# Second attention: the values of four heads weighed in one stretch in every second slot

## The chip, the cores and the metric

The kernel runs on one core of a Trainium2 chip. The metric is the time of one execution on the device, in microseconds (us). A core has five engines that each work through their own instructions in order and wait for each other by semaphores: TensorE (PE in the rows, its weight loads PEld), VectorE (DVE), ScalarE (ACT), GpSimd (POOL) and SyncE (SP, which issues DMAs).

## What is computed

The kernel computes four residual steps over 64 sequences of 128 rows of 128 numbers: an attention over a context, a feed-forward step with a choice of experts, a second attention, and a quantised feed-forward step. The change lies in the second attention:

```python
x = layer_norm(x, ln_m_g, ln_m_b)           # the context, 77 rows
lat = layer_norm(latents, ln_l_g, ln_l_b)   # the 128 rows of the sequence
q = lat @ Wq                                # 16 heads of 64
kv_input = jnp.concatenate([x, lat], axis=1)    # 205 rows
k, v = jnp.split(kv_input @ Wkv, 2, axis=-1)
dots = jnp.einsum('bhid,bhjd->bhij', q, k) * scale
attn = jax.nn.softmax(dots, axis=-1)
out = jnp.einsum('bhij,bhjd->bhid', attn, v)
return out.reshape(b, m, heads * dim_head) @ Wout
```

## The kernel before

The second attention is `attention1` (line 1016). It takes the 64 sequences (batches) one by one, in a software pipeline: `pipelined_wide` calls `step(late, n, t, p)`, in which n is the batch in work, `late` the one before it, whose last steps are done meanwhile, and t the one after it, which is being prepared. A step is cut into eight slots; slot s belongs to heads 2s and 2s + 1. Every engine has a `step` of its own, and its order of work is the order in which that function calls things.

TensorE's slot s does, in this order: `scores` of slot s (six products of 206 columns, L47 to L49 with `a_kv` and `a_g`); `turn_probs` of the slot three before (four transposes, L1306); `weigh` of the slot five before (L1317), which multiplies the turned probabilities with the values; in slot 1 `turn_rows` of the next batch (L1344, L1345); in odd slots `values` (three products of 512 columns, L47 to L49 with `wv`); in slots 0, 2 and 4 `queries` for the next chunk of four heads (L1336); in slot 6 `queries` of the next batch's first chunk, and then `project` of the batch before (L1352). `lagging` (line 1080) turns a lag into batch and slot: what doesn't fit into the batch is done in the following step's first slots, for `late`.

`weigh` writes 64 columns of the array at a time: the two heads of a slot stand side by side in the array's columns, and each goes over two blocks of rows (128 and 77). The four calls of `matmul` are eight products in the trace, and eight weight loads of 64 columns. All heads' results go into one PSUM bank, NUM, four slots to a half.

The way of a slot's heads through the engines: VectorE takes the maximum (`keep_max`, L1134), ScalarE the exponential with its sum (`exponential`, L1222), VectorE the reciprocal (`invert`, L1140, called one slot later and ahead of that slot's maximum), GpSimd scales (L1118), TensorE turns (`turn_probs`, three slots later), and the turned probabilities are copied from PSUM to one of four buffers by `keep_probs`: on ScalarE (L1230) for slots 1, 4 and 6, on VectorE (L1146) for the others (`BY_ACT`, line 1073). `kept` (line 1075) is TensorE's wait for that copy. `keep_probs` itself waits until the buffer's former content, four slots older, has been weighed (`av_done`).

The way of the queries: `queries` fills one PSUM bank with 512 columns, ScalarE rounds them (`high_queries`, L1250, the first thing in an odd slot), VectorE subtracts the rounded part (`low_queries`, L1175, in an odd slot after `invert` and ahead of `keep_max`), and the scores of the following even slot wait for that (`g_lo_ready`).

ScalarE also copies the values out of PSUM (`keep_values`, L1244, even slots, ahead of the exponential) and the outputs (`keep_outputs`, L1236, at the end of slots 0 and 4, once the half's four slots are weighed). SyncE loads a context and parks a finished batch per step (L1099, L1095).

Of the kernel before, what the change touches and what calls it, by code (L numbers as in the profile page):

```python
# [32 lines left out]
P = 128  # L33
# [5 lines left out]
def wait(eng, sem, value):  # L39

    if not isinstance(value, int) or value > 0:
        eng.wait_ge(sem, value)


def three_products(pe, out, a, b, start, stop):

    pe.matmul(out, a[0], b[0], start=start, stop=False)  # L47
    pe.matmul(out, a[0], b[1], start=False, stop=False)  # L48
    return pe.matmul(out, a[1], b[0], start=False, stop=stop)  # L49
# [31 lines left out]
def pipelined_wide(eng, n, step):  # L81


    step(None, 0, 1, 0)
    step(0, 1, 2, 1)
    if n > 4:
        with eng.Fori(1, n // 2 - 1) as i:
            step(2 * i - 1, 2 * i, 2 * i + 1, 0)
            step(2 * i, 2 * i + 1, 2 * i + 2, 1)
    step(n - 3, n - 2, n - 1, 0)  # L90
    step(n - 2, n - 1, None, 1)
    step(n - 1, None, None, 0)
# [923 lines left out]
def attention1(nc, dram, T, bank):  # L1016
# [8 lines left out]
    BLOCKS = ((0, P), (P, S))  # L1025
    J = P + S
    with ExitStack() as stack:
# [9 lines left out]
        v = core.sb("a1_v", [P, 2, 2, 16, 64], F32)  # L1037
# [4 lines left out]
        turnedP = core.sb("a1_turned_probs", [P, 4, 2, 2, P], F32)  # L1042
# [23 lines left out]
        av_done = core.sem("a1_av_done")  # L1066
# [5 lines left out]
        TURN, GB, VB, SCORES, PT, NUM = bank[0], bank[1], bank[2], bank[3:5], bank[5:7], bank[7]  # L1072
        BY_ACT = (1, 4, 6)

        def kept(eng, m, s):

            mine = [k for k in range(8) if (k in BY_ACT) == (s in BY_ACT)]
            wait(eng, kept_by_act if s in BY_ACT else kept_by_dve, len(mine) * m + mine.index(s) + 1)

        def lagging(late, n, s, lag, f):  # L1080

            m, k = (n, s - lag) if s >= lag else (late, s - lag + 8)
            if m is not None:
                f(m, k)
# [3 lines left out]
        @block.sync  # L1088
        def _(sp):
            sp.dma_start(ctx[:, 0, :], dram["ctx"][0]).then_inc(ctx_in[0], 16)  # L1090
            sp.dma_start(ctx[:, 1, :], dram["ctx"][1]).then_inc(ctx_in[1], 16)
            def park(b):

                sp.wait_ge(x_ready, b + 1)
                sp.dma_start(dram["x_parked"][b], T["x"][:, b, :]).then_inc(parked, 16)  # L1095

            def load(b, k):
                sp.wait_ge(cn_ready, b - 1)
                sp.dma_start(ctx[:, k, :], dram["ctx"][b]).then_inc(ctx_in[k], 16)  # L1099

            load(2, 0)
            load(3, 1)
            with sp.Fori(2, NB // 2) as pair:
                for k in range(2):
                    load(2 * pair + k, k)
                    park(2 * pair + k - 4)
            for b in range(NB - 4, NB):
                park(b)
            sp.wait_ge(parked, 16 * NB)
# [171 lines left out]
        @block.tensor  # L1281
        def _(pe):
            pe.wait_ge(zeroed, 1)

            def scores(n, s, p):

                pe.wait_ge(g_lo_ready, 4 * n + s // 2 + 1)
                if s == 0:
                    pe.wait_ge(kv_lo_ready, n + 1)
                wait(pe, exp_done, 8 * n + s - 1)  # L1290
                for i in range(2):
                    h = slice((2 * s + i) * P, (2 * s + i + 1) * P)
                    mm = three_products(pe, SCORES[s % 2][:, 256 * i:256 * i + J + 1], (g_hi[:, h], g_lo[:, h]),
                                        (kv_hi[:, p, :], kv_lo[:, p, :]), True, True)
                mm.then_inc(scores_done, 1)

            def turn_probs(m, s):

                pe.wait_ge(scaled, 8 * m + s + 1)
                if s >= 2:  # L1300
                    kept(pe, m, s - 2)
                else:
                    kept(pe, m - 1, s + 6)
                for k, (at, rows) in enumerate(BLOCKS):
                    for i in range(2):
                        mm = pe.transpose(PT[s % 2][0:rows, (2 * k + i) * P:(2 * k + i + 1) * P], probs[:, s % 4, i, at:at + rows], T["ident"][:, :])  # L1306
                mm.then_inc(probs_turned, 1)

            def weigh(m, s, p):

                kept(pe, m, s)
                if s % 4 == 0:
                    pe.wait_ge(v_kept, 4 * m + 2 + s // 2)
                    wait(pe, oT_ready, 2 * m + s // 4)
                for k, (_, rows) in enumerate(BLOCKS):
                    for e in range(2):
                        mm = pe.matmul(NUM[64 * e:64 * e + 64, (s % 4) * P:(s % 4 + 1) * P], v[0:rows, p, k, 2 * s + e, :],  # L1317
                                       turnedP[0:rows, s % 4, k, e, :], start=(k == 0), stop=(k == 1))
                mm.then_inc(av_done, 1)

            def values(n, j, p):

                half, k = divmod(j, 2)
                at, rows = BLOCKS[k]
                pe.wait_ge(kv_lo_ready, n + 1)
                wait(pe, v_kept, 4 * n + j)
                w = slice(512 * half, 512 * half + 512)
                three_products(pe, VB[0:rows, :], (kv_hi[:, p, at:at + rows], kv_lo[:, p, at:at + rows]),
                               (T["wv"][0][:, w], T["wv"][1][:, w]), True, True).then_inc(v_done, 1)

            def queries(n, c, p):
                if c == 0:
                    pe.wait_ge(kv_ready, 2 * n + 2)
                wait(pe, g_lo_ready, 4 * n + c)
                for i in range(4):
                    mm = pe.matmul(GB[:, i * P:(i + 1) * P], T["m"][:, 4 * c + i, :], kv[:, p, 0:P], start=True, stop=True)  # L1336
                mm.then_inc(g_done, 1)

            def turn_rows(t):
                pe.wait_ge(xn_ready, t + 1)  # L1340
                pe.wait_ge(cn_ready, t + 1)
                wait(pe, kv_ready, 2 * t)
                wait(pe, x_ready, t - 2)
                pe.transpose(TURN[:, 0:P], xn[:, :], T["ident"][:, :])  # L1344
                pe.transpose(TURN[:, P:J], cn[:, :], T["ident"][0:S, 0:S]).then_inc(turned, 1)  # L1345

            def project(b, t):
                pe.wait_ge(oT_ready, 2 * b + 2)
                if t is not None:
                    pe.wait_ge(kv_ready, 2 * t + 2)  # L1350
                for k in range(8):
                    mm = pe.matmul(TURN[:, 384:512], oT[:, k, :], T["w_out1"][:, k, :], start=(k == 0), stop=(k == 7))  # L1352
                mm.then_inc(y_done, 1)

            def step(late, n, t, p):
                q = 1 - p
                for s in range(8):
                    if n is not None:
                        scores(n, s, p)
                    lagging(late, n, s, 3, turn_probs)  # L1360
                    lagging(late, n, s, 5, lambda m, k: weigh(m, k, p if s >= 5 else q))
                    if s == 1 and t is not None:
                        turn_rows(t)
                    if n is not None and s % 2:
                        values(n, s // 2, p)
                    if n is not None and s % 2 == 0 and s < 6:
                        queries(n, s // 2 + 1, p)
                    if s == 6 and t is not None:
                        queries(t, 0, q)
                    if s == 6 and late is not None:  # L1370
                        project(late, t)
            for k in range(2):
                pe.matmul(PT[k][:, :], kv[:, 0, 0:P], kv[:, :, :], start=True, stop=True)
            turn_rows(0)
            queries(0, 0, 0)
            pipelined_wide(pe, NB, step)


# [662 lines left out]
```

## Time and profile before

| | us |
|---|---|
| median of 3 runs | 2770.57 (2767.05 to 2772.23) |
| the profiled execution | 2770.69 |
| its span, first to last instruction | 2768.9 |
| second attention in it, about | 829 to 2327 |

The profile is of one execution. Its page gives the busy time of each engine; the table by stretches gives the same for a part of the span; the order in time lists instructions with their start, their duration, the engine and line, what is written and read, and in brackets the idle time of the engine just before and what ended it. "issue" means that no other engine's work is seen to have ended it. A weight load (PEld) can start while earlier products still run, so the starts of loads show the pace of TensorE.

### The profile page before, as it was taken

To read this page: it belongs to the slowest core of one execution; us is meant where nothing else is said; L and a number is where in the kernel's file an instruction comes from. 1 tells how busy PE (TensorE), PEld (TensorE's weight loads), DVE (VectorE), ACT (ScalarE), POOL (GpSimd) and SP (SyncE) were. 2 spreads that over 40 slices of the span, in tenths; PEclk is the share of its full clock that TensorE was granted. 3 is DMA by queue.
4 is the path that set the end of the run, shared out by engine and by line. 5 is a ranking of instruction groups with operands and counts; after the bars stand their busy time and mean duration, and the time that the engine had idled before them with its cause. 6 is when DMAs were issued, how large, how long until landed. Compare 5 with 4: busy or idle time off the path is not lost. (4 is left out here: it accounts for less than half of the span.)

```text
span 2768.9 us, 65564 instructions
## 1 busy us (share of the span) xinstructions
PE 2405.1 (87%) x20653; PEld 1987.6 (72%) x20653; DVE 1879.5 (68%) x4424; ACT 1510.2 (55%) x4207; POOL 882.5 (32%) x977
## 2 busy tenths in 40 slices
PE   1899998599989999999999999999999995766506
PEld 1677776477768888888888888888888885544406
DVE  4788885877765555555555555555555553979986
ACT  1566665222225666666666666666666663336676
POOL 0677776100002333332232233332232232324400
PEclk9999997699999999999999999999999998987758
DMA  4000000000000000000000000000000000000004
GB/s 132 15 14 14 13 13 2 0 1 0 0 2 4 5 5 5 5 5 5 5 5 5 5 5 5 5 5 5 5 5 5 5 4 4 0 0 0 0 0 121
DMA packets 54485, 29.64 MB, mean 11 GB/s; under 512 B 12529, under 2 KB 51954, under 8 KB 54434
## 3 DMA queue, kind: packets, MB, share of 16 engines
q1 hardware_dynamic: 49024, 25.02, 3.3%
q10 hardware_dynamic: 5410, 4.00, 0.6%
q8 instruction: 26, 0.43, 0.1%
q14 instruction: 25, 0.20, 0.0%
HBM read 20.61 MB, written 8.39 MB: 10 GB/s over the span
## 5 line engine op out<-in xcount | busy, mean ns | idle before, releaser
L1118 POOL TENSOR_TENSOR a_probs<-a_probs,a_rden 128x410 f32<-128x410 f32 x512 | 445.4, 870 | 1048.6 <-DVE a_rden L1140 1048.6
L1222 ACT ACTIVATE a_probs<-bank,a_negmax 128x205 f32<-128x205 f32 x1024 | 432.5, 427 | 499.6 <-DVE a_negmax L1134 491.4
L1134 DVE TENSOR_REDUCE a_negmax<-bank 128x2 f32<-128x410 f32 x512 | 297.4, 581 | 128.2 <-PE bank L49 120.4
L1175 DVE TENSOR_TENSOR a_g_lo<-bank,a_g_hi 128x512 fp32r<-128x512 f32 x256 | 177.1, 692 | 286.9 <-ACT a_g_hi L1250 226.4
L1317 PE MATMUL bank<-a_turned_probs,a_v 128*64 128x128 f32 (+1 forms) x4096 | 337.4, 285 | 0.2 <-ACT a_oT L1236 0.2
L1306 PE MATMUL bank<-ident,a_probs 128*128 128x128 f32 (+1 forms) x2048 | 307.9, 273 | 0.0
L1336 PE MATMUL bank<-a_kv,wq_wk 128*128 128x128 f32 x2048 | 298.1, 289 | 0.8 <-DVE a_kv L1163 0.8
L47 PE MATMUL bank<-a_kv_hi,a_g_hi 128*128 128x206 f32 x1024 | 294.4, 288 | 2.0 <-DVE a_g_lo L1175 2.0
L49 PE MATMUL bank<-a_kv_hi,a_g_lo 128*128 128x206 f32 x1024 | 282.5, 276 | 0.0
L48 PE MATMUL bank<-a_kv_lo,a_g_hi 128*128 128x206 f32 x1024 | 281.8, 275 | 0.0
L1336 PEld LDWEIGHTS bank<-a_kv,wq_wk 128*128 128x128 f32 x2048 | 249.4, 192 | 44.5 <-issue 43.4
L1317 PEld LDWEIGHTS bank<-a_turned_probs,a_v 128*64 128x64 f32 (+1 forms) x4096 | 213.9, 136 | 82.1 <-issue 82.1
L1306 PEld LDWEIGHTS bank<-ident,a_probs 128*128 128x128 f32 (+1 forms) x2048 | 226.1, 144 | 0.5 <-issue 0.2
L1146 DVE COPY a_turned_probs<-bank 128x512 f32<-128x512 f32 x320 | 218.6, 683 | 2.5 <-PE bank L1306 2.5
L1140 DVE RECIPROCAL a_rden<-a_den 128x2 f32<-128x2 f32 x512 | 84.4, 165 | 186.1 <-ACT a_probs L1222 184.0
L47 PEld LDWEIGHTS bank<-a_kv_hi,a_g_hi 128*128 128x128 f32 x1024 | 195.9, 191 | 19.7 <-DVE a_g_lo L1175 3.2
L48 PEld LDWEIGHTS bank<-a_kv_lo,a_g_hi 128*128 128x128 f32 x1024 | 195.9, 191 | 11.4
L1222 ACT ACTIVATION_READ_ACCUMULATOR a_probs<-bank,a_negmax 128x1 f32 x1024 | 200.4, 196 | 0.0
L49 PEld LDWEIGHTS bank<-a_kv_hi,a_g_lo 128*128 128x128 f32 x1024 | 196.7, 192 | 0.0
L1250 ACT CAST a_g_hi<-bank 128x512 fp32r<-128x512 f32 x256 | 151.9, 594 | 77.1 <-PE bank L1336 71.9
L534 ACT COPY a_turned_probs<-bank 77x512 f32<-77x512 f32 x256 | 135.8, 582 | 87.9 <-PE bank L597 87.9
L414 POOL TENSOR_TENSOR a_probs<-a_probs,a_rden 128x616 f32<-128x616 f32 x128 | 154.5, 1226 | 41.3 <-DVE a_rden L471 41.2
(279 smaller groups left out, 5207.8 us busy)
## 6 DMA issues: line engine op xcount, KB each, us to landing
a_ctx<-in_ctx SPq DMA_DIRECT2D x128, 38.5 KB
x_parked<-x SPq DMA_DIRECT2D x64, 64.0 KB, 1.6
x<-x_parked SPq DMA_DIRECT2D x16, 256.0 KB, 2.9
out_x<-x SPq DMA_DIRECT2D x16, 256.0 KB, 2.4
a_mask<-in_mask SPq DMA_DIRECT2D x16, 154.0 KB, 2.5
gate_up_raw<-in_gate_up ACTq DMA_DIRECT2D x1, 768.0 KB
blockstart<-in_blockstart ACTq DMA_DIRECT2D x1, 512.0 KB
wq_by_dim<-in_wq ACTq DMA_DIRECT2D x1, 512.0 KB
```

Source lines behind the costliest of these rows:

```text
L47: pe.matmul(out, a[0], b[0], start=start, stop=False)
L48: pe.matmul(out, a[0], b[1], start=False, stop=False)
L49: return pe.matmul(out, a[1], b[0], start=False, stop=stop)
L414: nc.gpsimd.tensor_tensor(probs[:, p, h, :], probs[:, p, h, :], rden[:, h].unsqueeze(2).to_broadcast([P, 8, S]), ALU.mult).then_inc(scaled, 1)
L1118: nc.gpsimd.tensor_tensor(probs[:, s % 4, :, :], probs[:, s % 4, :, :], rden[:, 2 * s:2 * s + 2].unsqueeze(2).to_broadcast([P, 2, J]), ALU ...
L1134: nc.vector.tensor_reduce(negmax[:, 2 * s:2 * s + 2], SCORES[s % 2][:, :].rearrange("p (h j) -> p h j", h=2)[:, :, 0:J], AX.X, ALU.max, ne ...
L1146: nc.vector.tensor_copy(turnedP[:, s % 4, :, :, :], PT[s % 2][:, :].rearrange("p (k h t) -> p k h t", k=2, h=2)).then_inc(kept_by_dve, 1)
L1175: nc.vector.tensor_tensor(g_lo[:, 512 * c:512 * c + 512], GB[:, :], g_hi[:, 512 * c:512 * c + 512].bitcast(F32), ALU.subtract).then_inc(g_ ...
L1222: e = nc.scalar.activation(probs[:, s % 4, i, :], SCORES[s % 2][:, 256 * i:256 * i + J], ACT.Exp, bias=negmax[:, h:h + 1], accum_out=den[: ...
L1306: mm = pe.transpose(PT[s % 2][0:rows, (2 * k + i) * P:(2 * k + i + 1) * P], probs[:, s % 4, i, at:at + rows], T["ident"][:, :])
L1317: mm = pe.matmul(NUM[64 * e:64 * e + 64, (s % 4) * P:(s % 4 + 1) * P], v[0:rows, p, k, 2 * s + e, :], turnedP[0:rows, s % 4, k, e, :], sta ...
L1336: mm = pe.matmul(GB[:, i * P:(i + 1) * P], T["m"][:, 4 * c + i, :], kv[:, p, 0:P], start=True, stop=True)
```

## The change

`weigh` is called in even slots only, and then does two slots, s and s + 1, one behind the other. It waits for both slots' kept probabilities, and counts both with one increment of 2. The lag becomes six slots for the first of the two, five for the second, as it was for both. Odd slots have no `weigh` left. No other engine's work is changed, and no DMA.

```diff
             def weigh(m, s, p):
 
                 kept(pe, m, s)
+                kept(pe, m, s + 1)
                 if s % 4 == 0:
                     pe.wait_ge(v_kept, 4 * m + 2 + s // 2)
                     wait(pe, oT_ready, 2 * m + s // 4)
-                for k, (_, rows) in enumerate(BLOCKS):
-                    for e in range(2):
-                        mm = pe.matmul(NUM[64 * e:64 * e + 64, (s % 4) * P:(s % 4 + 1) * P], v[0:rows, p, k, 2 * s + e, :],
-                                       turnedP[0:rows, s % 4, k, e, :], start=(k == 0), stop=(k == 1))
-                mm.then_inc(av_done, 1)
+                for u in (s, s + 1):
+                    for k, (_, rows) in enumerate(BLOCKS):
+                        for e in range(2):
+                            mm = pe.matmul(NUM[64 * e:64 * e + 64, (u % 4) * P:(u % 4 + 1) * P], v[0:rows, p, k, 2 * u + e, :],
+                                           turnedP[0:rows, u % 4, k, e, :], start=(k == 0), stop=(k == 1))
+                mm.then_inc(av_done, 2)
...
                     lagging(late, n, s, 3, turn_probs)
-                    lagging(late, n, s, 5, lambda m, k: weigh(m, k, p if s >= 5 else q))
+                    if s % 2 == 0:
+                        lagging(late, n, s, 6, lambda m, k: weigh(m, k, p if s >= 6 else q))
```

## Rows read from the trace of the kernel before

**Rows 1.** The page, part 1: busy us, share of the span, instructions.
```profile
PE 2405.1 (87%) x20653; PEld 1987.6 (72%) x20653; DVE 1879.5 (68%) x4424; ACT 1510.2 (55%) x4207; POOL 882.5 (32%) x977
```

**Rows 2.** By stretches: us, busy PE, PEld, DVE, ACT, POOL, clock, DMA, GB/s.
```profile
1400.00:1600.00 200.00, 200.00 (x1774) 171.30 (x1774) 117.81 (x292) 122.46 (x396) 60.03 (x69) 1.00 0.02 5
```

**Rows 3.** In order of time, TensorE's weight loads over one batch: start, duration.
```profile
1507.99 0.19 PEld L47 LDWEIGHTS bank<-a_kv_hi,a_g_hi 128*128 128x128 f32 x1
...
1508.68 0.44 PEld L1306 LDWEIGHTS bank<-ident,a_probs 128*128 128x128 f32 x4
1509.28 0.42 PEld L1317 LDWEIGHTS bank<-a_turned_probs,a_v 128*64 128x64 f32 x8 [0.16 <-issue]
1509.87 0.14 PEld L1344 LDWEIGHTS bank<-ident,a_xn 128*128 128x128 f32 x1 [0.17 <-issue]
...
1513.50 0.19 PEld L47 LDWEIGHTS bank<-a_kv_hi,a_g_hi 128*128 128x128 f32 x1
...
1515.92 0.19 PEld L47 LDWEIGHTS bank<-a_kv_hi,a_g_hi 128*128 128x128 f32 x1
...
1518.81 0.19 PEld L47 LDWEIGHTS bank<-a_kv_hi,a_g_hi 128*128 128x128 f32 x1
...
1521.27 0.19 PEld L47 LDWEIGHTS bank<-a_kv_hi,a_g_hi 128*128 128x128 f32 x1
...
1525.95 0.19 PEld L47 LDWEIGHTS bank<-a_kv_hi,a_g_hi 128*128 128x128 f32 x1
...
1531.26 0.19 PEld L47 LDWEIGHTS bank<-a_kv_hi,a_g_hi 128*128 128x128 f32 x1
```

**Rows 4.** The waits of the whole span: total us, times, longest us.
```profile
PEld bank L1317 <- issue: 82.1, 510, 0.4
...
PEld bank L1336 <- issue: 43.4, 252, 0.2
```

**Rows 5.** In order of time, weight loads at the end of the stage.
```profile
2322.11 1.30 PEld L1317 LDWEIGHTS bank<-a_turned_probs,a_v 128*64 128x64 f32 x24 [0.16 <-issue]
```

**Rows 6.** In order of time, first batch, slots 3 and 4, no weighing yet.
```profile
841.38 0.45 PEld L1306 LDWEIGHTS bank<-ident,a_probs 128*128 128x128 f32 x4
...
841.79 0.15 PEld L47 LDWEIGHTS bank<-wv_hi,a_kv_hi 128*77 128x77 f32 x1
...
842.14 0.15 PEld L49 LDWEIGHTS bank<-wv_hi,a_kv_lo 128*77 128x77 f32 x1
...
842.63 0.69 DVE L1175 TENSOR_TENSOR a_g_lo<-bank,a_g_hi 128x512 fp32r<-128x512 f32 x1 [0.31 <-ACT a_g_hi L1250]
...
843.37 0.19 PEld L47 LDWEIGHTS bank<-a_kv_hi,a_g_hi 128*128 128x128 f32 x1 [1.09 <-DVE a_g_lo L1175]
```

**Rows 7.** In order of time, ScalarE in slots 3 to 5 of that batch.
```profile
1513.81 0.59 ACT L1250 CAST a_g_hi<-bank 128x512 fp32r<-128x512 f32 x1 [0.48 <-PE bank L1336]
1515.73 0.43 ACT L1222 ACTIVATE a_probs<-bank,a_negmax 128x205 f32<-128x205 f32 x1 [1.34 <-DVE a_negmax L1134]
...
1517.62 0.43 ACT L1222 ACTIVATE a_probs<-bank,a_negmax 128x205 f32<-128x205 f32 x1 [0.22 <-DVE a_negmax L1134]
...
1518.44 0.58 ACT L1230 COPY a_turned_probs<-bank 128x512 f32<-128x512 f32 x1
1518.91 0.60 ACT L1236 COPY a_oT<-bank 128x512 f32<-128x512 f32 x1
1519.39 0.61 ACT L1250 CAST a_g_hi<-bank 128x512 fp32r<-128x512 f32 x1
```

**Rows 8.** In order of time, VectorE in the same slots.
```profile
1514.52 0.69 DVE L1175 TENSOR_TENSOR a_g_lo<-bank,a_g_hi 128x512 fp32r<-128x512 f32 x1 [0.98 <-PE bank L49]
...
1516.70 0.17 DVE L1140 RECIPROCAL a_rden<-a_den 128x2 f32<-128x2 f32 x1 [0.41 <-ACT a_probs L1222]
1517.00 0.58 DVE L1134 TENSOR_REDUCE a_negmax<-bank 128x2 f32<-128x410 f32 x1
...
1520.03 0.69 DVE L1175 TENSOR_TENSOR a_g_lo<-bank,a_g_hi 128x512 fp32r<-128x512 f32 x1 [1.28 <-ACT a_g_hi L1250]
```

## Prediction, made blind

> **What bounds the kernel now.** I read the page first: TensorE is busy for most of the span [rows 1], but that sum covers stages with different limits, so the second view is the table by stretches, taken inside the second attention [rows 2]. There the granted clock is 1.00 (the 2.4 GHz level), ScalarE works 61% of the time, VectorE 59%, and TensorE has no idle time that the matmul column shows. The third view is TensorE's own order of weight loads over one batch [rows 3]. A batch has eight slots of two heads. Slot 1 begins at 1507.99 and again at 1531.26: a batch costs 23.27 us, and every load follows the one before it, except at one place in every slot: the loads of `weigh` start 0.16 us after the last load of the transposes, and whatever comes behind `weigh` starts 0.17 us after its last load. The list of waits gives the same for the whole stage: 510 times before `weigh`, 82.1 us, and 252 times before `queries`, 43.4 us, with no engine named as the releaser [rows 4]. So the stage is TensorE's, and these gaps are paid in full: `weigh` adds no other work between the last transpose and the next step.
>
> That the gaps belong to entering and leaving `weigh`, and not to its waits, is shown at the end of the stage, where three calls of `weigh` with nothing but their waits between them appear as one run of 24 loads in 1.30 us [rows 5]. A run of 8 takes 0.42 [rows 3], so each further call costs (1.30 - 0.42) / 2 = 0.44 us and has no gap.
>
> **What one slot loses and the next gains.** At the start of the stage there are slots without `weigh`. There the values' first load follows the first of the four transposes by 0.41 us (841.38 to 841.79), without a gap [rows 6]. With `weigh` the same stretch is 0.60 us (1508.68 to 1509.28), and `weigh` itself holds 0.59 us to the next step (1509.28 to 1509.87) [rows 3].
> - An odd slot without `weigh`: scores 0.69 (1507.99 to 1508.68), transposes 0.41, values 0.35 to their third load (841.79 to 842.14) and about 0.23 from there to the next slot (an estimate: slot 3's values take 2.42 - 0.69 - 0.60 - 0.59 = 0.54 in all, behind a gap, so at least 0.19): 1.68 us. Slot 3 now takes 2.42 (1513.50 to 1515.92) [rows 3]. It loses 0.74.
> - An even slot with two calls: slot 4 now takes 2.89 (1515.92 to 1518.81); it gains 0.44 and takes 3.33.
> - A pair of slots therefore saves 0.30, a batch of four pairs 1.20 by this reckoning, and 4 x (0.16 + 0.17) = 1.32 by the gaps alone. Over 64 batches that is 77 to 84 us. This would be the whole result if TensorE never waited for others.
>
> **What the shorter odd slots uncover.** Now the other engines have to be laid beside it. The scores of slots 2, 4 and 6 need a new chunk of 512 query columns. `queries` computes it at the end of the even slot before; ScalarE rounds it (`high_queries`), VectorE takes the rest (`low_queries`), and TensorE has only the odd slot to fill meanwhile. From the start of slot 3: the rounding starts at +0.31 (1513.81), the rest at +1.02 (1514.52) [rows 7, 8]; from there to the scores it took 0.74 us where they did wait for it (842.63 to 843.37) [rows 6]. So the chunk is there at +1.76. Today the odd slot lasts 2.42 and hides this with 0.66 to spare; at 1.68 it is late by 0.08 in slot 3. In slot 1 `turn_rows` covers it with 0.20 (slots 1 and 2 take 5.51 now, slots 3 and 4 5.31 [rows 3]).
>
> In slot 5 it is later, because ScalarE is. From the rest of chunk 2 (+1.02) the queues go, each in its order: exponential of slot 3 1.21 later (1514.52 to 1515.73); the reciprocal of slot 3, which stands on VectorE ahead of the maximum of slot 4, 0.97 after that (to 1516.70); that maximum at once behind it, 0.08 to 0.14 (an estimate from the reciprocal's 0.17 and from VectorE starting its next step before a step's printed end; today it starts 0.30 later, at 1517.00, since it waits for scores, which will be 0.66 earlier); its exponential 0.62 later (1517.00 to 1517.62); keeping the turned probabilities 0.82 later (1518.44), keeping the outputs 0.47 later (1518.91), the rounding of chunk 3 0.48 later (1519.39), the rest 0.64 later (1520.03) [rows 7, 8], the scores 0.74 later. The sum is 1.02 + 1.21 + 0.97 + 0.11 + 0.62 + 0.82 + 0.47 + 0.48 + 0.64 + 0.74 = 7.08 from the start of slot 3 to that of slot 6. TensorE's own work there is 1.68 + 3.33 + 1.72 (slot 5 is 2.46 now, 1518.81 to 1521.27, less 0.74) = 6.73. With the 0.08 of slot 3 in it, the wait is 0.35 us a batch.
>
> The other slots are free of it. Chunk 0 is computed at slot 6 ahead of `project`, so slot 7 has time. In slot 1 ScalarE is done with slot 0's outputs early: the even slot's 3.33 gives it 0.44 more than it has today.
>
> **Waits added or moved.** `weigh` now waits for the second slot's kept probabilities as well (`kept(s + 1)`); everything behind it on TensorE would wait too. That slot's probabilities are weighed five slots behind their scores, as before, and the first slot's six, so this costs nothing. `keep_probs` waits until the buffer four slots back has been weighed. That now happens up to one slot later, still one slot ahead of the slot in which VectorE or ScalarE asks. `keep_outputs` asks at the end of slots 0 and 4, about 3.5 us into slot 4, and its pair is weighed by about 2.5 us (0.8 scores, 0.6 transposes, 1.03 pair). If that cover were gone, ScalarE would stand with the rounding queued behind it. No DMA is moved; the two calls give one increment of 2.
>
> **The sum.** A batch: pair 1 and 2 1.88 + 3.33, pair 3 and 4 1.76 + 3.33, slot 5 up to the scores of slot 6 7.08 - 5.09 = 1.99, slot 6 4.68 + 0.44 = 5.12 (1521.27 to 1525.95), pair 7 and 0 1.68 + 3.33. That is 22.42, against 23.27 now: 0.85 us a batch, or 1.32 - 0.35 = 0.97 where the gaps alone are counted. Times 64 this is 54 to 62 us, and I take 57, since the slots' rows give the lower figure with an estimate in it; filling and draining may change this by about 1 us. The profiled execution took 2770.69 us (its span 2768.9 and 1.8 around it), practically the median of 2770.57. So 2770.7 less 57 is 2714 us.
>
> **Rivals.**
> - The cover holds: the hops between engines are shorter than their rows, and all gaps are gained. 77 to 84 us: 2687 to 2694. For it: TensorE is the only engine without idle time, and 61% and 59% leave much room [rows 2]. Against it: the order of the queues, worked out above, not their load. The Trainium skill (Perfetto Trace Analysis, section Identifying Performance Opportunities) says that improving a kernel generally means improving its most-contended engine; by that rule this would be the outcome, and the trace agrees as far as TensorE's 200.00 busy us in 200.00 go.
> - The chain costs more in one place: slot 6 waits for its chunk as long as slot 4 of the first batch did, 1.0 us (843.37 against 842.14 + 0.23 [rows 6]). Then 1.20 - 1.08 = 0.12 a batch is left: 2763; halfway, 2738.
> - Slower: the round trip of a chunk binds. The same 1.0 us stands in two of slots 2, 4 and 6; with 0.08 in the third the waits are 2.08 us a batch against 1.20 saved, 0.88 x 64 = 56 us: 2827. It decides from 1.20 us of waits a batch, 3.4 times what I find. For it: that row was a slot without `weigh`. Against it: in the first batch TensorE ran whole slots ahead of ScalarE, with even slots without a pair in them. The Trainium skill (TensorEngine Tiling (Array Packing), section Performance Considerations, PSUM Bottleneck) speaks for it: a faster TensorE can hand the bound to the evacuation of PSUM. By the rows it does so for 0.35 us a batch.
> - The change doesn't do what it says: the gap returns between the two heads' groups, since each begins with 128 rows and ends with 77. Then nothing is saved and TensorE does the same work: 2770. The run of 24 loads speaks against it.
>
> **How the numbers follow.** My forecast (2700 to 2728) has 0.62, the held cover 0.17, one longer wait 0.09, no change 0.05, slower 0.07. A difference under 0.2%, 5.5 us, can't be told from none here. So faster is 0.62 + 0.17 + 0.09 = 0.88, same 0.05, slower 0.07. The range takes in the held cover at its far end and the longer wait halfway: 2685 to 2740.
>
> **What would show it.** Right: TensorE's runs of `weigh` loads are of 16 in about 0.86 us, with gaps before and behind in even slots only, half as many; odd slots go from transposes to values without a gap; slot 6 begins on VectorE's `low_queries`, late by about 0.3 us, slot 4 by less than 0.1, slot 2 not at all; a batch takes 22.3 to 22.5 us. Wrong: a gap inside the 16; waits of TensorE for kept probabilities or in slot 2; ScalarE standing at `keep_outputs`; a clock below 1.00 in the stage.

## The result, and the profile after

The changed kernel takes 2711.01 us (median of 4 runs, 2709.41 to 2711.67), the kernel before 2770.95 beside it: a ratio of 0.978, with an interval of 0.977 to 0.979. That is 60 us less, where 57 were forecast. The profiled execution has a span of 2709.7 us.

The page, part 1, of the changed kernel: busy us, share of the span, instructions.

```profile
PE 2343.4 (86%) x20653; PEld 1983.2 (73%) x20653; DVE 1879.8 (69%) x4424; ACT 1502.6 (55%) x4207; POOL 882.2 (33%) x977
```

As many matmuls and loads as before [rows 1], and the other engines' sums moved by 8 us at most: only the time that TensorE's matmul column shows as busy fell, by 62 us. It had counted the gaps in, so it is no measure of how close TensorE is to being full. The stretch of [rows 2] after the change:

```profile
1400.00:1600.00 200.00, 199.52 (x1847) 177.51 (x1845) 122.75 (x304) 126.83 (x412) 62.61 (x72) 1.00 0.02 5
```

The granted clock is 1.00 (the 2.4 GHz level) as before.

In order of time, TensorE's weight loads over one batch of the changed kernel (start, duration, idle time before), the answer to [rows 3]; `queries` is L1338 now, `weigh` L1319:

```profile
1503.75 0.19 PEld L47 LDWEIGHTS bank<-a_kv_hi,a_g_hi 128*128 128x128 f32 x1
...
1505.65 0.19 PEld L47 LDWEIGHTS bank<-a_kv_hi,a_g_hi 128*128 128x128 f32 x1
...
1508.97 0.19 PEld L47 LDWEIGHTS bank<-a_kv_hi,a_g_hi 128*128 128x128 f32 x1
...
1509.67 0.44 PEld L1306 LDWEIGHTS bank<-ident,a_probs 128*128 128x128 f32 x4
1510.07 0.15 PEld L47 LDWEIGHTS bank<-wv_hi,a_kv_hi 128*77 128x77 f32 x1
...
1510.81 0.19 PEld L47 LDWEIGHTS bank<-a_kv_hi,a_g_hi 128*128 128x128 f32 x1 [0.25 <-issue]
...
1511.50 0.44 PEld L1306 LDWEIGHTS bank<-ident,a_probs 128*128 128x128 f32 x4
1512.10 0.86 PEld L1319 LDWEIGHTS bank<-a_turned_probs,a_v 128*64 128x64 f32 x16 [0.16 <-issue]
1513.13 0.97 PEld L1338 LDWEIGHTS bank<-a_kv,wq_wk 128*128 128x128 f32 x8 [0.17 <-issue]
1514.02 0.19 PEld L47 LDWEIGHTS bank<-a_kv_hi,a_g_hi 128*128 128x128 f32 x1
...
1516.12 0.19 PEld L47 LDWEIGHTS bank<-a_kv_hi,a_g_hi 128*128 128x128 f32 x1 [0.48 <-issue]
...
1521.12 0.19 PEld L47 LDWEIGHTS bank<-a_kv_hi,a_g_hi 128*128 128x128 f32 x1
...
1522.79 0.19 PEld L47 LDWEIGHTS bank<-a_kv_hi,a_g_hi 128*128 128x128 f32 x1
...
1526.12 0.19 PEld L47 LDWEIGHTS bank<-a_kv_hi,a_g_hi 128*128 128x128 f32 x1
```

Slot 1 begins at 1503.75 and at 1526.12: 22.37 us a batch. The reader is to see three things. The 16 loads of two slots stand in one run of 0.86 us, with one gap before and one behind. In slot 3 the values follow the transposes by 0.40 us (1509.67 to 1510.07) without a gap. And two gaps are new, ahead of the scores of slots 4 and 6 (0.25 and 0.48).

The same over all batches: `turn_rows` runs once a batch, and these lines give its 64 loads in each kernel, shortest, median and longest in ns, and the start of the first and of the last.

```profile
L1344 PEld LDWEIGHTS bank<-ident,a_xn x64: 137/138/230, 828.7 to 2278.0; 128*128 128x128 f32 x64
L1346 PEld LDWEIGHTS bank<-ident,a_xn x64: 140/142/230, 827.6 to 2220.7; 128*128 128x128 f32 x64
```

From the first to the last it takes 1449.3 us before and 1393.1 after. Ahead of the first nothing was changed, yet its start differs from one profiled run to another: 827.6 us in the changed kernel is the earliest, 832.2 (in a run below) the latest. So a few us of a difference between two whole times can stem from there, and where that matters the experiments are also compared by this distance, called the batches' time below.

The waits of the whole span (total us, times, longest) answer [rows 4]: 255 gaps before `weigh` where 510 stood, and 40.9 us where 82.1 stood. `queries` comes behind `weigh` in every even slot, as before, and keeps its 43.2; the gaps that are gone behind `weigh` are those of the odd slots.

```profile
PEld bank L47 <- issue: 100.7, 136, 5.7
...
PEld bank L1338 <- issue: 43.2, 252, 0.2
...
PEld bank L1319 <- issue: 40.9, 255, 0.2
```

The first of these lines hides the new waits for query chunks. They are put down to "issue" although VectorE's `low_queries` ended 0.12 us before the load in slot 6 (1515.31 + 0.69 against 1516.12). One sees that in the order of time, ScalarE and VectorE in slots 3 to 6 of that batch, the answer to [rows 7, 8]:

```profile
1509.28 0.59 ACT L1250 CAST a_g_hi<-bank 128x512 fp32r<-128x512 f32 x1 [0.42 <-PE bank L1338]
1511.21 0.43 ACT L1222 ACTIVATE a_probs<-bank,a_negmax 128x205 f32<-128x205 f32 x1 [1.34 <-DVE a_negmax L1134]
...
1512.89 0.43 ACT L1222 ACTIVATE a_probs<-bank,a_negmax 128x205 f32<-128x205 f32 x1
...
1513.72 0.58 ACT L1230 COPY a_turned_probs<-bank 128x512 f32<-128x512 f32 x1
1514.19 0.60 ACT L1236 COPY a_oT<-bank 128x512 f32<-128x512 f32 x1
1514.67 0.61 ACT L1250 CAST a_g_hi<-bank 128x512 fp32r<-128x512 f32 x1
```

```profile
1509.99 0.69 DVE L1175 TENSOR_TENSOR a_g_lo<-bank,a_g_hi 128x512 fp32r<-128x512 f32 x1 [0.93 <-PE bank L49]
...
1512.18 0.17 DVE L1140 RECIPROCAL a_rden<-a_den 128x2 f32<-128x2 f32 x1 [0.40 <-ACT a_probs L1222]
1512.27 0.58 DVE L1134 TENSOR_REDUCE a_negmax<-bank 128x2 f32<-128x410 f32 x1
...
1515.31 0.69 DVE L1175 TENSOR_TENSOR a_g_lo<-bank,a_g_hi 128x512 fp32r<-128x512 f32 x1 [1.28 <-ACT a_g_hi L1250]
```

The chain of the prediction is there link by link: from slot 3's start 0.31 and 1.02 to the rounding and the rest of chunk 2, then 1.22, 0.97, 0.09, 0.62, 0.83, 0.47, 0.48, 0.64, and 0.81 from the rest of chunk 3 to the scores. That is 7.15 us, and each link is within 0.02 of what the prediction took for it, but for the last. Of the signs of being wrong that the prediction listed, none stands here: no gap inside the 16, none ahead of slot 2, no wait for kept probabilities in the list, and ScalarE at `keep_outputs` waits for TensorE once in the whole span, 1.8 us. Of the signs of being right, one was missed by a little: slot 4 was to be late by less than 0.1, and slot 3 takes 1.84 where slot 7, which ends in no wait, takes 1.67.

### The profile page after: what moved, and what is told of

Its sections match the earlier page's. It is cut to its first block and busy times, and to the rows that moved or that the text cites. A ratio compares the mean times of both kernels' runs of the same rounds, so it can differ in the third digit from the quotient of the medians.

```text
span 2709.7 us, 65789 instructions
## 1 busy us (share of the span) xinstructions
PE 2343.4 (86%) x20653; PEld 1983.2 (73%) x20653; DVE 1879.8 (69%) x4424; ACT 1502.6 (55%) x4207; POOL 882.2 (33%) x977
## 5 line engine op out<-in xcount | busy, mean ns | idle before, releaser
L47 PE MATMUL bank<-a_kv_hi,a_g_hi 128*128 128x206 f32 x1024 | 303.3, 296 | 6.1 <-DVE a_g_lo L1175 2.9
L1338 PE MATMUL bank<-a_kv,wq_wk 128*128 128x128 f32 x2048 | 298.1, 289 | 0.8 <-DVE a_kv L1163 0.8
L1338 PEld LDWEIGHTS bank<-a_kv,wq_wk 128*128 128x128 f32 x2048 | 249.4, 192 | 44.3 <-issue 43.2
L1319 PE MATMUL bank<-a_turned_probs,a_v 128*64 128x128 f32 (+1 forms) x4096 | 281.4, 278 | 0.0
L1319 PEld LDWEIGHTS bank<-a_turned_probs,a_v 128*64 128x64 f32 (+1 forms) x4096 | 219.8, 136 | 41.0 <-issue 40.9
```

Of the source, the lines that this page charges most:

```text
L1319: mm = pe.matmul(NUM[64 * e:64 * e + 64, (u % 4) * P:(u % 4 + 1) * P], v[0:rows, p, k, 2 * u + e, :], turnedP[0:rows, u % 4, k, e, :], sta ...
```

## The experiments

Two things had to be told apart from rivals. First, that the saving is the gap on entering and leaving a stretch of 64-column products, and not the place in even slots, the lag or the waits. Second, that the new waits are the query chunk's round trip, at one place made longer by ScalarE's queue, and how much they cost. All diffs are against the changed kernel, cut where "..." stands; all times are medians beside the kernel before on the same chip.

**Apart, with the queries between.** Both slots are weighed in even slots, with the change's lags, but as two stretches: `weigh` does one slot again and is called twice.

```diff
                 kept(pe, m, s)
-                kept(pe, m, s + 1)
...
-                for u in (s, s + 1):
...
-                mm.then_inc(av_done, 2)
+                mm.then_inc(av_done, 1)
...
                     if s == 6 and t is not None:
                         queries(t, 0, q)
+                    if s % 2 == 0:
+                        lagging(late, n, s, 5, lambda m, k: weigh(m, k, p if s >= 5 else q))
```

> Both slots are weighed in even slots with the lags of the change, but apart: the first before the queries, the second behind them. Theory 1 (each stretch of 64-column products pays 0.16 to 0.17 us on entering and on leaving, however many heads are in it): eight stretches a batch again, the saving is gone, a batch is back at 23.2 to 23.4 us and the run at 2766 to 2778 us; the gap stands before and behind each of the two groups of 8 loads. Theory 2 (the saving comes from the place in even slots, from the longer lag or from fewer waits and increments): 2711 us as with the change, and no gap behind the queries.

Measured: 2800.49 us, 1.011 of before (1.009 to 1.013). The saving is gone, which refutes theory 2, but 22 us more are lost than theory 1 allowed. The waits of the whole span show a new one, which the changed kernel's list has only once, with 1.8 us:

```profile
ACT a_oT L1236 <- PE bank L1317: 113.0, 127, 1.8
```

ScalarE's copy of the outputs (slots 0 and 4) now waits for the second group, which comes behind the queries, and the rounding of the next chunk is queued behind that copy: the cover that the prediction named for `keep_outputs` is gone here. One batch in order of time, ScalarE at the end of slots 4 and 0, and the first scores' loads of slots 6 and 2:

```profile
1507.97 0.59 ACT L1236 COPY a_oT<-bank 128x512 f32<-128x512 f32 x1 [0.68 <-PE bank L1317]
1508.46 0.59 ACT L1250 CAST a_g_hi<-bank 128x512 fp32r<-128x512 f32 x1
...
1520.70 0.59 ACT L1236 COPY a_oT<-bank 128x512 f32<-128x512 f32 x1 [1.08 <-PE bank L1317]
1521.18 0.59 ACT L1250 CAST a_g_hi<-bank 128x512 fp32r<-128x512 f32 x1
```

```profile
1509.89 0.19 PEld L47 LDWEIGHTS bank<-a_kv_hi,a_g_hi 128*128 128x128 f32 x1 [0.42 <-issue]
...
1522.71 0.19 PEld L47 LDWEIGHTS bank<-a_kv_hi,a_g_hi 128*128 128x128 f32 x1 [0.28 <-issue]
```

The wait ahead of slot 6 stays nearly what it is in the changed kernel (0.48), although the even slots are longer again, the one ahead of slot 4 is gone, and the one ahead of slot 2 is new. Theory 1, with a batch as before, had left such waits out.

**Apart, with the transposes between.** Whether that copy explains the 22 us was left open, so the split was made again in a place where both groups are done before the queries. `weigh` does one slot here too.

```diff
+                    if s % 2 == 0:
+                        lagging(late, n, s, 6, lambda m, k: weigh(m, k, p if s >= 6 else q))
                     lagging(late, n, s, 3, turn_probs)
                     if s % 2 == 0:
-                        lagging(late, n, s, 6, lambda m, k: weigh(m, k, p if s >= 6 else q))
+                        lagging(late, n, s, 5, lambda m, k: weigh(m, k, p if s >= 5 else q))
```

> The two slots weighed apart again, but now with the four transposes between them (first slot, transposes, second slot, queries, all in even slots), so that both are done before the queries, as with the change, and ScalarE's copy of the outputs doesn't have to wait for them. Theory 1 (a gap on entering and on leaving each stretch; what the run with the queries in between lost beyond that was ScalarE waiting for the late second group): eight stretches, 4 x 0.33 = 1.3 us a batch lost against the change, less what of its waits is then hidden: a batch takes 23.3 to 23.5 us and the run 2770 to 2783. Theory 2 (each split costs about 1.4 us a batch, as the other run had it, wherever the groups stand): 2795 to 2805.

Measured: 2770.11 us, 0.999 of before (0.998 to 1.000): the time of the kernel before, with everything in even slots and the longer lag. Theory 1 holds, at the lower end of its range, and theory 2 falls. The loads of one even slot show the second pair of gaps:

```profile
1507.18 0.19 PEld L49 LDWEIGHTS bank<-a_kv_hi,a_g_lo 128*128 128x128 f32 x1
1507.48 0.42 PEld L1317 LDWEIGHTS bank<-a_turned_probs,a_v 128*64 128x64 f32 x8
1508.07 0.43 PEld L1306 LDWEIGHTS bank<-ident,a_probs 128*128 128x128 f32 x4 [0.17 <-issue]
1508.66 0.42 PEld L1317 LDWEIGHTS bank<-a_turned_probs,a_v 128*64 128x64 f32 x8 [0.16 <-issue]
1509.25 0.97 PEld L1336 LDWEIGHTS bank<-a_kv,wq_wk 128*128 128x128 f32 x8 [0.17 <-issue]
```

Ahead of the first group no gap is printed, since the scores' last load runs for 0.19 us; from start to start it is 0.30 (1507.18 to 1507.48), where the transposes follow the same load by 0.14 in an odd slot (1510.69 to 1510.83). So it is in the run before this one ahead of the second group, which starts 1.09 after the queries' first load, where in the changed kernel the scores do so after 0.89.

That the time is just the one before is two things together. Slots 0, 2 and 4 take about 0.3 us more than in the changed kernel (slot 2: 3.62 and not 3.32), and slot 5 takes 1.82 and not 2.10, since the longer even slots hide a part of the wait ahead of slot 6; 0.25 ahead of slot 4 is still there. ScalarE's copy of the outputs waits for TensorE only 3.2 us in the whole span, not 113.0, and slots 1 and 5 take 1.91 and 1.82 where the run with the queries between has 2.13 and 2.03. These two slots make 0.43 us a batch, or 28 us of the 30 that lie between the two runs.

**All 128 columns.** The same waits, tiles and order, but no product of 64 columns.

```diff
-                            mm = pe.matmul(NUM[64 * e:64 * e + 64, (u % 4) * P:(u % 4 + 1) * P], v[0:rows, p, k, 2 * u + e, :],
-                                           turnedP[0:rows, u % 4, k, e, :], start=(k == 0), stop=(k == 1))
+                            mm = pe.matmul(NUM[:, (u % 4) * P:(u % 4 + 1) * P], v[0:rows, p, k, 2 * u:2 * u + 2, :].rearrange("r h d -> r (h d)"),
+                                           turnedP[0:rows, u % 4, k, e, :], start=(k == 0 and e == 0), stop=(k == 1 and e == 1))
```

> The change, with each product of the weighing made over all 128 columns of the array (both heads' values against one head's probabilities, and the two heads' products added up, so the sums of the heads are not kept apart). As many products, none side by side any more. Theory 1 (the gap is paid for changing between products of 128 and of 64 columns): no gap before the 16 loads nor behind them; they take about 0.11 us each, as those of the queries, 1.78 in all and not 0.86, and with the gaps gone an even slot takes 3.88 us and not 3.33, a batch 24.2, the run about 2830 (2815 to 2845). Theory 2 (the gap belongs to the waits of the weighing or to its operands): 0.16 and 0.17 stay, a batch takes 25.5, the run 2910 or more.

Measured (two runs): 2839.52 us, 1.024 of before (1.022 to 1.026), inside theory 1's 2815 to 2845. No gap is left on either side:

```profile
1511.38 0.44 PEld L1306 LDWEIGHTS bank<-ident,a_probs 128*128 128x128 f32 x4
1511.79 1.86 PEld L1319 LDWEIGHTS bank<-a_turned_probs,a_v 128*128 128x128 f32 x16
1513.57 0.97 PEld L1338 LDWEIGHTS bank<-a_kv,wq_wk 128*128 128x128 f32 x8
```

So the gap goes with the change between 128 and 64 columns. It doesn't go with every change in the number of columns: in the changed kernel the values' loads of 77 columns stand among those of 128 without one (1510.07 above). The Trainium skill (TensorEngine Tiling (Array Packing), section Tiling Modes) says that changing the tiling mode drains TensorE; the traces agree as far as each change has a gap, and give its price here, 0.16 us on the way in and 0.17 on the way out. They also show why the kernel pays it: two heads side by side take 0.86 us for 16 products, at full width they take 1.78 (1511.79 to 1513.57).

**The outputs copied behind the exponential of slot 5.** Now the second question. This takes one ScalarE copy out of the chain that slot 6 ends.

```diff
-                    if s in (0, 4) and late is not None:
+                    if s in (0, 5) and late is not None:
                         keep_outputs(late, s // 4)
```

> The change, with ScalarE's copy of the second half's outputs moved from the end of slot 4 to the end of slot 5, behind the rounding of chunk 3. Theory 1 (slot 6 waits because that copy stands ahead of the rounding on ScalarE): the rounding starts when the queries are done, 0.31 us into slot 5 and not 0.65, slot 6 begins some 0.34 us earlier, its wait falls from 0.48 to about 0.1, and 64 batches give 19 to 22 us: 2689 to 2693. Theory 2 (slot 6 waits for the length of the chain through VectorE or for TensorE's own queue): within 3 us of 2711.

Measured: 2729.16 us, 0.985 of before (0.983 to 0.986): 18 us slower than the change, where both theories had it faster or the same. In one batch, the loads from the scores of slot 6 on:

```profile
1503.68 0.19 PEld L47 LDWEIGHTS bank<-a_kv_hi,a_g_hi 128*128 128x128 f32 x1
...
1504.42 0.44 PEld L1306 LDWEIGHTS bank<-ident,a_probs 128*128 128x128 f32 x4
1505.60 0.89 PEld L1319 LDWEIGHTS bank<-a_turned_probs,a_v 128*64 128x64 f32 x16 [0.74 <-issue]
```

And ScalarE's copy in the same batch, with a line of the waits of the whole span that puts the wait of `weigh`'s products down to it, once in nearly every batch; the changed kernel's list has no such line:

```profile
1504.91 0.58 ACT L1236 COPY a_oT<-bank 128x512 f32<-128x512 f32 x1
```

```profile
PE bank L1319 <- ACT a_oT L1236: 31.5, 63, 0.5
```

Slot 5 took 1.75 us here (1501.93 to 1503.68), where it took 2.10: the wait of the scores did fall, as theory 1 says. But the 16 loads stand behind a gap of 0.74 and not 0.16. `weigh` of slot 6 begins a new half and needs the bank that this copy empties (`oT_ready`), and the copy ended at about 1505.5. What is won is 0.35, what is lost 0.58, and the difference of 0.23 times 64 is 15 us. Of the 18 measured, 14.6 lie in the batches' time (1407.7 us against 1393.1); in the profiled run the first `turn_rows` began 4.1 us later than in the changed kernel's. The expectation overlooked this second customer of the copy.

**The outputs copied behind the rounding.** The same, but early enough for `weigh`, in time in which ScalarE is idle.

```diff
                     if s % 2 and s < 7 and n is not None:
                         high_queries(n, (s + 1) // 2)
+                    if s == 5 and late is not None:
+                        keep_outputs(late, 1)
...
-                    if s in (0, 4) and late is not None:
-                        keep_outputs(late, s // 4)
+                    if s == 0 and late is not None:
+                        keep_outputs(late, 0)
```

> The change, with the second half's outputs copied in slot 5 between the rounding of chunk 3 and the exponential, in time in which ScalarE stands idle, and early enough for the weighing of slot 6, which waits for this copy. Theory 1 (slot 6 waits because the copy is queued ahead of the rounding; where it came behind the exponential of slot 5 it was too late for the weighing): the scores of slot 6 begin 0.34 us earlier, the 16 loads of slot 6 follow with 0.16 and no more, and 64 batches give 20 to 22 us: 2688 to 2692. Theory 2 (the copy only moves the wait to another place): 2707 us or more.

Measured: 2694.45 us, 0.972 of before (0.970 to 0.973): 17 us faster than the change, which is against theory 2 and 2.5 us short of theory 1's 2688 to 2692. The batches' time is 19.3 us shorter (1373.8 us); the first `turn_rows` began 3.4 us later. In its trace slot 5 takes 1.75 us (1508.40 to 1510.15), and the 16 loads follow with 0.16.

**The outputs copied twice.** The other direction. (The new tile and its semaphore are declared further up.)

```diff
...
                 if half == 0:
                     wait(act, y_done, m)
+                if half == 1:
+                    wait(act, spared, m)
+                    nc.scalar.copy(spare[:, :, :], NUM[:, :].rearrange("p (k t) -> p k t", k=4)).then_inc(spared, 1)
```

> The change, with the copy of the second half's outputs made twice (the first time into a tile that nobody reads), which holds ScalarE 0.47 us longer ahead of the rounding of chunk 3. Theory 1 (this queue is the chain that slot 6 ends): slot 6 begins 0.47 to 0.52 us later in every batch, 30 to 33 us in all: 2741 to 2744. Theory 2 (ScalarE has room, 63% busy in the stage): within 5 us of 2711.

Measured: 2744.46 us, 0.990 of before (0.989 to 0.992), 33.5 us slower than the change. The gap ahead of slot 6 grew from 0.48 to 0.97 us:

```profile
1511.14 0.19 PEld L47 LDWEIGHTS bank<-a_kv_hi,a_g_hi 128*128 128x128 f32 x1 [0.97 <-issue]
```

The time is 0.5 us beyond theory 1's range. The batches' time is 30.3 us longer (1423.4 us), 0.49 for each batch, which is the whole of the added copy, though ScalarE is busy only 63% of the time in the changed kernel's stage (126.83 of 200 us). The chain decides, not the load.

**Stretches in the odd slots.** If the odd slots are too short for the round trip, the stretch should stand in them.

```diff
-                    if s % 2 == 0:
-                        lagging(late, n, s, 6, lambda m, k: weigh(m, k, p if s >= 6 else q))
+                    if s % 2:
+                        lagging(late, n, s, 5, lambda m, k: weigh(m, k, p if s >= 5 else q))
```

ScalarE's `keep_outputs` moves to the beginning of slots 0 and 4, since a half is complete by then.

> The same stretches of two slots, but in the odd slots (lags 5 and 4), between the transposes and the values, and with the outputs copied first thing in slots 0 and 4. Theory 1 (the waits left are those of the odd slots being too short for the round trip of a chunk): odd slots take about 2.88, even ones 2.10, the round trip of 1.76 is covered, no scores wait for a chunk, a batch takes 22.05 us, and the run 2689 to 2693. Theory 2 (TensorE waits for something else, or the shorter lag makes it wait for kept probabilities instead): 2705 us or more, with an idle time before the 16 loads longer than 0.16.

Measured: 2685.81 us, 0.969 of before (0.967 to 0.971), 25 us faster than the change and 3 below theory 1's figure. The loads of one odd and one even slot:

```profile
1500.70 0.86 PEld L1319 LDWEIGHTS bank<-a_turned_probs,a_v 128*64 128x64 f32 x16 [0.16 <-issue]
1501.73 0.14 PEld L47 LDWEIGHTS bank<-wv_hi,a_kv_hi 128*77 128x77 f32 x1 [0.17 <-issue]
...
1502.27 0.19 PEld L47 LDWEIGHTS bank<-a_kv_hi,a_g_hi 128*128 128x128 f32 x1
...
1504.38 0.19 PEld L47 LDWEIGHTS bank<-a_kv_hi,a_g_hi 128*128 128x128 f32 x1
```

Apart from the two at the stretch there is no gap, neither ahead of the scores nor anywhere else in the batch. This edit moved the stretch and the copy together; their shares weren't measured apart.

**Four slots to a stretch.** The last step of the same law: a whole half of the bank in one stretch, in slots 3 and 7, with eight buffers for the turned probabilities.

```diff
-                for u in (s, s + 1):
+                for u in range(s, s + 4):
...
-                mm.then_inc(av_done, 2)
+                mm.then_inc(av_done, 4)
...
-                    if s % 2 == 0:
-                        lagging(late, n, s, 6, lambda m, k: weigh(m, k, p if s >= 6 else q))
+                    if s in (3, 7):
+                        lagging(late, n, s, 7, lambda m, k: weigh(m, k, p if s >= 7 else q))
```

The buffers are then taken by `s` and not `s % 4`, `weigh` waits for the kept probabilities of all four slots, the waits on `av_done` allow 7 slots and not 3, `keep_outputs` comes first in slots 0 and 4, and slot 1's probabilities are kept in slot 5 behind the rounding.

> Stretches of four slots, in slots 3 and 7 alone, with eight buffers of turned probabilities instead of four, the outputs copied first thing in slots 0 and 4, and slot 1's probabilities kept in slot 5 behind the rounding. Theory 1 (a gap on entering and on leaving a stretch, and waits where an odd slot is too short for a chunk): two stretches a batch save 2 x 0.33 = 0.66 us against stretches of two slots without waits (2686 us with the stretches in odd slots), and the short slots 1 and 5 give 0.1 to 0.3 of it back: 2650 to 2663. Theory 2 (waits eat it up, for chunks or for kept probabilities): 2680 or more.

Measured: 2647.94 us, 0.955 of before (0.954 to 0.957): the fastest of these runs, 2 us below theory 1's range. One batch has two such runs of loads, and short waits for chunks where an odd slot has no stretch (here slot 5):

```profile
1500.91 1.74 PEld L1320 LDWEIGHTS bank<-a_turned_probs,a_v 128*64 128x64 f32 x32 [0.16 <-issue]
1502.82 0.14 PEld L47 LDWEIGHTS bank<-wv_hi,a_kv_hi 128*77 128x77 f32 x1 [0.17 <-issue]
...
1507.32 0.19 PEld L47 LDWEIGHTS bank<-a_kv_hi,a_g_hi 128*128 128x128 f32 x1 [0.23 <-issue]
```

## Why the prediction was right

- **The gaps belong to the stretch.** Right, and shown from both sides: splitting the stretch again brought the old time back (2770), full-width products have no gap, and going from eight stretches a batch to four and to two without the long waits gave 2771, 2686 and 2648. Four stretches a batch fewer are 85 us, or 0.33 us for each stretch, which is 0.16 and 0.17. Two fewer give 38 us, 0.59 a batch of 0.66, with the short waits of the last trace and the other edits of that run in it.
- **The slots.** An odd slot was put at 1.68 and takes 1.67 (slot 7), with `turn_rows` 1.88 and takes 1.90; an even one was put at 3.33 and takes 3.32 (slot 2).
- **The round trip in slot 3.** It was put at 1.76, 0.08 late. Slot 3 takes 1.84, but slot 4, which begins late, is 0.12 shorter than forecast (3.21). The first load has a lead that it can lose: in slot 2, which has no wait, the scores' second load follows it by 0.22 us (1505.65, 1505.87), in slot 4 by 0.11 (1510.81, 1510.92). From slot 3 to slot 5 it is 5.05 where 5.09 was forecast.
- **The chain to slot 6.** 7.08 was the sum, 7.15 is measured. The largest miss is the last link, from the rest of the chunk to the scores: 0.81 here and 0.82 ahead of slot 4, and not 0.74, a row of the first batch. Here too slot 6 gives 0.12 back (5.00 and not 5.12). That this chain runs through ScalarE's copy of the outputs was argued from queue order; lengthening it by one copy made the batches' time 30.3 us longer, and taking the copy out at a good place made it 19.3 shorter.
- **The sum.** 22.42 us a batch was forecast, 22.37 is measured: 0.90 less than before and not 0.85. That it is so close is in part luck: the last link was taken too short by 0.07 and 0.08, and late loads lose only their lead, which gives back 0.12 twice; the sum knew neither. The 57 us were a choice between 54 and 62, not a result of the rows. Of the 59.2 us between the two spans (2768.9 and 2709.7), 56.2 lie in the batches' time and 1.9 behind it, where the last two batches drain; 1.1 lie ahead of it, in steps that the change leaves alone.
- **The rivals.** The held cover (2687 to 2694) did not come about, but was within reach: with the stretch in the odd slots it is 2686. The longer wait (1.0 us ahead of slot 6) was 0.48; with the outputs copied twice it is 0.97, and the run 2744. The slower case needed 1.20 us of waits a batch. Its mechanism, ScalarE waiting for TensorE at `keep_outputs` with the rounding queued behind it, shows in the run with the queries between the groups, but at a smaller price: gaps of 0.42 and 0.28, with the saving gone as well, and a run 30 us (1%) slower than the kernel before. A gap between the two heads' groups is nowhere inside the runs of 16.
- **What was not foreseen** is in the expectations, not in the forecast. They treated the copy of the outputs as work that could be moved if only the rounding came earlier, and forgot that `weigh` of slots 2 and 6 waits for it. The prediction had listed what waits for `weigh`, and not what `weigh` waits for once a copy moves.

## What to carry to other kernels

Where an engine without idle time shows the same short gap around one kind of step, count how often it enters and leaves that step: grouping the steps is worth the gaps (here 0.33 us for each stretch saved), less what the emptied slots no longer cover. Before grouping, ask what the step covered where it stood; a slot that is emptied must still be longer than the round trip through the other engines that ends in the next one, so group into the slots that need the cover. A copy that is moved out of one chain has a second customer: look for what waits for its semaphore, not only for what is queued behind it.

## What the runs showed of the hardware

The price of a change between loads of 128 and of 64 columns is per change and not per product: a run of 8, 16 or 32 loads of 64 columns has 0.16 us before it and 0.17 behind it, and products over 128 and over 77 rows mixed within it show no gap (16 loads in 0.86 us, 32 in 1.74). Loads of 77 columns among those of 128 have none either. And a wait of TensorE can be listed as "issue" although it is a wait for data: ahead of slot 6 the row says so, with VectorE's step ended 0.12 us before, and doubling ScalarE's copy doubled that gap, from 0.48 to 0.97.
